# A two-layer convolution and attention kernel: opening loads reordered, one residual added in PSUM

## What was changed

Preparation: the loads that ScalarE issues keep only the weights and vectors; the second image is issued once these have landed, and the tables, biases and identity fills (`later`) follow it on SyncE's queue, ahead of the third image. Statistics of the second image, and the casts of the bias, go behind the weight preparation. `kblk` and `yw` move to the outer scope, and their fills and the window order of the first two units into the preparation, on GpSimd and ScalarE.

Attention: the first two units' projections go round four PSUM banks instead of one; only the edge columns of the output tiles are zeroed; the remaining fill for the second slot goes behind the first row maxima.

Finish: for the first image, two float32 matmuls per group with the identity times 256 add `x` to the pointwise product in PSUM, ScalarE writes the sum straight into `xr`, and VectorE takes only the statistics. The loads of images 2 and 3 move to group 8 of images 0 and 1.

```diff
+        kblk = [tile(mid, f"kblk{s}", [P, 2, HALF, UW, PIX], F16) for s in range(2)]
+        yw_hi = [tile(mid, f"yw_hi{i}", [P, UW, PIX], F16) for i in range(2)]
+        yw_lo = [tile(mid, f"yw_lo{i}", [P, UW, PIX], F16) for i in range(2)]
         gn = tile(mid, "gn", [P, B, 9], F32)
+        def windows(part, s):
+            c0 = 1 + UC * (s % 2)
+            return part[:, 1:1 + WS, c0:c0 + UC].rearrange("p r (w c) -> p w r c", w=UW)
...
-                     (ident[:], ident_d), (mask[:], mask_d), (negmask[:], negmask_d), (pick[:], pick_d),
-                     (vpool[:], vpool_d), (flip[:], flip_d),
-                     (bias_raw[:], bias_t), (bias_nraw[PIX:P], bias_n),
-                     *((q1[s][PIX:P, i, :], eyes_d) for s in range(2) for i in range(2)),
-                     *((kz_lo[s][g][PIX:P, i, :], eyes_d) for s in range(2) for g in range(2) for i in range(2)),
+                     (ident[:], ident_d),
                      (vec(BSTAT, PIX, P), b_static.rearrange("(p a) -> p a", a=1))]
...
+            later = [(mask[:], mask_d), (negmask[:], negmask_d), (pick[:], pick_d), (vpool[:], vpool_d), (flip[:], flip_d),
+                     (bias_raw[:], bias_t), (bias_nraw[PIX:P], bias_n),
+                     *((q1[s][PIX:P, i, :], eyes_d) for s in range(2) for i in range(2)),
+                     *((kz_lo[s][g][PIX:P, i, :], eyes_d) for s in range(2) for g in range(2) for i in range(2))]
...
-                for b in range(3):
-                    load_x(b)
+                load_x(0)
+                sp.wait_ge(s_w, LOADED)
+                load_x(1)
+                for dst, src in later:
+                    sp.dma_start(dst, src).then_inc(s_wb, 16)
+                load_x(2)
                 sp.wait_ge(s_ylo, 2)
                 load_x(3)
+                sp.wait_ge(s_wb, 16 * len(later))
...
+                for slot in range(2):
+                    pool.memset(kblk[slot][0:PIX], 0.0).then_inc(s_zero, 1)
+                    for g in range(2):
+                        pool.memset(kz_lo[slot][g][0:PIX], 0.0).then_inc(s_zero, 1)
+                pool.wait_ge(s_ylo, 1)
+                for s in range(2):
+                    for src, dst in ((slab_hi, yw_hi), (slab_lo, yw_lo)):
+                        pool.tensor_copy(dst[s][:].rearrange("p w (r c) -> p w r c", r=WS),
+                                         windows(src[0], s)).then_inc(s_zero, 1)
+                pool.wait_ge(s_zero, ZEROED + 18)
...
-                act.wait_ge(s_zero, ZEROED)
-                for slot in range(2):
-                    for hh in range(2):
-                        act.activation(shift[slot][hh][0:PIX, :], bias_raw[0:PIX, hh, :], ACT.Copy).then_inc(s_bias, 1)
-                act.activation(bias_q[PIX:P], bias_nraw[PIX:P], ACT.Copy).then_inc(s_bias, 1)
...
+                act.wait_ge(s_wb, 16 * len(later))
+                act.wait_ge(s_zero, ZEROED)
+                for slot in range(2):
+                    for hh in range(2):
+                        act.activation(shift[slot][hh][0:PIX, :], bias_raw[0:PIX, hh, :], ACT.Copy).then_inc(s_bias, 1)
+                act.activation(bias_q[PIX:P], bias_nraw[PIX:P], ACT.Copy).then_inc(s_bias, 1)
+                root(1)
+                act.wait_ge(s_bias, 5)
+                for slot in range(2):
+                    for hh in range(2):
+                        rows_ = bias_q[PIX:P, hh, :].rearrange("p (h i) -> p h i", h=HALF)
+                        act.activation(kblk[slot][PIX:P, hh], rows_.unsqueeze(2).to_broadcast([PIX, HALF, UW, PIX]), ACT.Copy)
+                for b in range(2, B):
...
-                moments(1)
...
-                channel_moments(1)
...
+                channel_moments(1)
+                dve.wait_ge(s_bias, 5)
+                for hh in range(2):
+                    dve.tensor_tensor(bias_lo[PIX:P, hh, :], bias_raw[0:PIX, hh, :], shift[0][hh][0:PIX, :], ALU.subtract)
                 channel_moments(2)
...
+            def projection_bank(n, g):
+                return (ps_p, ps_2[0], ps_2[1], ps_o[0])[(6 * n + g) % 4] if n < 2 else ps_p
...
-                        pe.wait_ge(s_yw, 2 * n + 2)
+                    bank_ = projection_bank(n, g)
+                    if g == 0 and n >= 2:
...
+                    back = 6 * n + g - (3 if n < 2 else 0)
+                    if n < UNITS and past(back):
+                        pe.wait_ge(s_lo, back)
...
+                pe.wait_ge(s_blank, 2 * BLANKS)
...
-                for part in (*o_t, pairs, rest):
-                    pool.memset(part[:].rearrange("p r f g -> p (r f g)"), 0.0).then_inc(s_blanked, 1)
                 for slot in range(2):
                     for g in range(2):
                         pool.memset(kz_hi[slot][g][:], 0.0).then_inc(s_blanked, 1)
-                        pool.memset(kz_lo[slot][g][0:PIX], 0.0).then_inc(s_blanked, 1)
-                for n in range(3):
-                    if n == 2:
-                        pool.wait_ge(s_proj, 7 * n - 8)
-                    for part in range(2):
-                        window_order(n, n, part)
+                    if slot == 0:
+                        for part in (*o_t, pairs, rest):
+                            pool.memset(ap(part, WS * WQ, 0, P, 0, [[WG, WS * PH], [WG - 1, 2]]), 0.0).then_inc(s_blanked, 1)
+                        pool.wait_ge(s_proj, 6)
+                        for part in range(2):
+                            window_order(2, 2, part)
...
-                def fill(slot):
-                    dve.memset(kblk[slot][0:PIX], 0.0).then_inc(s_blank, 1)
+                def fill_queries(slot):
                     for hh in range(2):
-                        dve.tensor_copy(kblk[slot][PIX:P, hh], broad(bias_q, hh)).then_inc(s_blank, 1)
                         for g in range(2):
                             dve.tensor_copy(qblk2[slot][g][PIX:P, :, hh].rearrange("p r (w i) -> p r w i", w=UW),
                                             broad_group(bias_lo, hh, g)).then_inc(s_blank, 1)
-                for n in range(2):
-                    fill(n)
-                    for g in range(GL):
-                        lo_parts(n, n, g)
-                    if n == 0:
-                        block_queries(0, 0, range(FOUR))
+                for g in range(GL):
+                    lo_parts(0, 0, g)
+                block_queries(0, 0, range(FOUR))
+                fill_queries(0)
+                for g in range(GL):
+                    lo_parts(1, 1, g)
                 for w in range(UW):
                     maxima(0, w)
                 max_operand(0, 0)
+                fill_queries(1)
...
-                load_x(2)
...
-                    if b == 1:
-                        load_x(3)
+                        if n == 8 and b < 2:
+                            load_x(b + 2)
...
-                            mm = pe.matmul(ps_w[j % 2][half, 0:GN], w[:, half], d[e][:, s], start=(i == 0), stop=(i == 2))
+                            mm = pe.matmul(ps_w[j % 2][half, 0:GN], w[:, half], d[e][:, s], start=(i == 0),
+                                           stop=(i == 2 and p > 0))
+                    if p == 0:
+                        rows_ = xr[0][:].rearrange("p (r o) -> p r o", r=H // BR)[:, :, (6 * q + j) * W:(6 * q + j + 1) * W]
+                        for half in halves:
+                            mm = pe.matmul(ps_w[j % 2][half, 0:GN].rearrange("p (k r g) -> p r g k", k=PH, r=H // BR),
+                                           scaled[:, half], rows_.rearrange("p r (g k) -> p r g k", k=PH),
+                                           start=False, stop=True)
...
+                    if p == 0:
+                        rows_ = xr[0][:].rearrange("p (r o) -> p r o", r=H // BR)[:, :, (6 * q + j) * W:(6 * q + j + 1) * W]
+                        act.activation(rows_.rearrange("p r (g k) -> p r g k", k=PH),
+                                       ps_w[j % 2][:, 0:GN].rearrange("p (k r g) -> p r g k", k=PH, r=H // BR),
+                                       ACT.Identity, bias=vec(BPW), scale=UNSCALE).then_inc(f_add, 1)
+                        return
...
+                    if p == 0:
+                        for j in groups:
+                            dve.wait_ge(f_add, 6 * q + j + 1)
+                            taken(j)
+                        return
...
+                dve.tensor_scalar(scaled[:], ident[:], WSCALE, None, ALU.mult).then_inc(f_scaled, 1)
```

More of the change, by code:

```diff
@@ L169, in build @@
             s_w = sem("weights_loaded")
+            s_wb = sem("tables_loaded")
             s_x = [sem(f"x_half_loaded{i}") for i in range(2 * B)]
@@ L318, in _ @@
                 last.then_inc(s_shi, 1)
-                for b in range(1, B):
+                act.wait_ge(s_wb, 16 * len(later))
[11 more added lines that the diff above has]
+                for b in range(2, B):
                     root(b)
@@ L346, in _ @@
```

(58 more changed lines are left out.)

## The computation

```python
x = x + L0(_gn(x))   # L0: qkv 1x1 conv, attention in 8x8 windows (16 heads of 8, position bias),
                     #     average pools of it along rows and along columns, plus a 1x1 and a 3x3 conv,
                     #     8x8 depthwise conv, scale and shift, 1x1 pointwise conv (w_pw)
x = x + L1(_gn(x))   # L1: first 64 channels: 3x3 depthwise conv with weights made from their means;
                     #     last 64: static 3x3 conv; then 1x1 fusion and bias
def _gn(v, G=32, eps=1e-05):
    g = v.reshape(B_, G, C_ // G, H_, W_)
    m = jnp.mean(g, axis=(2, 3, 4), keepdims=True)
    s = jnp.var(g, axis=(2, 3, 4), keepdims=True)
    return ((g - m) / jnp.sqrt(s + eps)).reshape(v.shape)
```

## Baseline

| | before |
|---|---|
| median of 3 runs | 2631.2 us (2627.17 to 2634.74) |
| the profiled execution | 2633.95 us |
| its span in the trace | 2632.2 us |
| PE busy | 2373.8 us (90%) |
| DVE busy | 2070.0 us (79%) |
| ACT busy | 1643.9 us (62%) |
| POOL busy | 1105.6 us (42%) |
| HBM read, written | 141.20 MB, 78.64 MB |

### Profiler output for the unedited kernel

The page is one execution under the profiler, slowest core; times in us unless marked ns, Lnnn a source line. Parts: engine busy times, 40 slices in busy tenths (PEclk is TensorE's granted clock), DMA queues, the critical chain, the costliest instruction groups (busy, mean ns, idle before and its releaser), DMA issues. The chain is left out here.

```text
span 2632.2 us, 77634 instructions
## 1 busy us (share of the span) xinstructions
PE 2373.8 (90%) x31302; PEld 1440.1 (55%) x31302; DVE 2070.0 (79%) x3776; ACT 1643.9 (62%) x3047; POOL 1105.6 (42%) x1169
## 2 busy tenths in 40 slices
PE   0279999999999999999999999997799975899899
PEld 0145555555555555555555555554466652566576
DVE  4768888888888888888888888886688857778673
ACT  1147766666667766666666766665688854555453
POOL 1225666666666666666666666665000002000000
PEclk9989999999999999999999999998899996999899
DMA  6224554455445555455444554454999967654742
GB/s 254 80 51 104 120 119 110 108 120 120 105 110 116 119 117 111 109 120 120 106 108 114 120 119 111 110 110 97 243 276 273 270 220 216 180 152 118 214 127 78
DMA packets 268389, 366.86 MB, mean 139 GB/s; under 512 B 175424, under 2 KB 226496, under 8 KB 266496
## 3 DMA queue, kind: packets, MB, share of 16 engines
q1 hardware_dynamic: 263472, 359.42, 53.8%
q10 hardware_dynamic: 4560, 2.48, 0.5%
HBM read 141.20 MB, written 78.64 MB: 84 GB/s over the span
## 5 line engine op out<-in xcount | busy, mean ns | idle before, releaser
L1008 POOL TENSOR_TENSOR p_lo<-p,p_hi 128x512 f16<-128x512 f32 x576 | 682.3, 1185 | 628.2 <-ACT p_hi L926 536.8
L925 ACT ACTIVATE p<-ps 128x512 f32<-128x512 f32 x576 | 343.9, 597 | 136.8 <-PE ps L804 130.9
L1087 DVE TENSOR_REDUCE mx<-ps 128x8 f32<-128x512 f32 x576 | 387.7, 687 | 19.3 <-PE ps L773 10.4
L926 ACT ACTIVATE p_hi<-ps 128x512 f16<-128x512 f32 x576 | 341.0, 592 | 0.0
L1586 PE MATMUL ps_y<-z,wd_hi 128*64 128x384 f16 x864 | 285.9, 331 | 11.1 <-DMA z<-zs_lo 11.1
L710 PE MATMUL ps_l<-slab_hi,wl_hi 128*128 128x384 f16 x864 | 287.9, 333 | 2.3
L712 PE MATMUL ps_l<-slab_hi,wl_lo 128*128 128x384 f16 x864 | 287.1, 332 | 0.0
L711 PE MATMUL ps_l<-slab_lo,wl_hi 128*128 128x384 f16 x864 | 287.0, 332 | 0.0
L1586 PE MATMUL ps_y<-z,ws_hi 128*64 128x384 f16 x864 | 286.0, 331 | 0.0
L1586 PE MATMUL ps_y<-z,wd_lo 128*64 128x384 f16 x864 | 285.7, 331 | 0.0
L1586 PE MATMUL ps_y<-z,ws_lo 128*64 128x384 f16 x864 | 285.5, 331 | 0.0
(11 more groups left out here) (208 smaller groups left out, 6412.6 us busy)
## 6 DMA issues: line engine op xcount, KB each, us to landing
qblk<-qblk SPq DMA_DIRECT2D x192, 384.0 KB, 5.2
attn_d<-o_t SPq DMA_DIRECT2D x48, 416.0 KB, 5.9
rest_d<-rest SPq DMA_DIRECT2D x48, 416.0 KB, 6.0
o_in<-attn_d SPq DMA_DIRECT2D x32, 624.0 KB, 8.8
r_in<-rest_d SPq DMA_DIRECT2D x32, 624.0 KB, 10.3
x_rows<-in_x SPq DMA_DIRECT2D x39, 480.0 KB, 6.2
xb<-in_x SPq DMA_DIRECT2D x8, 2304.0 KB, 17.4
kz_hi<-k_hi SPq DMA_DIRECT2D x192, 96.0 KB, 2.9
```

Source lines behind the costliest of these rows:

```text
L925: act.activation(p32[w % SLOTS][:], ps_2[w % 2][:], ACT.Exp)
L926: act.activation(p_hi[w % SLOTS][:], ps_2[w % 2][:], ACT.Exp).then_inc(s_exp, 1)
L1008: pool.tensor_tensor(p_lo[w % SLOTS][:], p32[w % SLOTS][:], p_hi[w % SLOTS][:], ALU.subtract).then_inc(s_plo, 1)
L1087: dve.tensor_reduce(mx[:, w * HALF:(w + 1) * HALF], ps_1[w % 2][:].rearrange("p (h j) -> p h j", h=HALF), AX.X, ALU.max).then_inc(s_max, 1)
```

## On the chip

Run time went down by 2.5%.

The change makes the kernel faster: 2565.5 us (2562.87 to 2565.53) against 2630.95 us (2627.17 to 2634.74) for the kernel before, medians of four runs each, ratio 0.9749 with a 95% interval of 0.9732 to 0.9766. The profiled execution of the kernel after took 2565.53 us with a span of 2563.2 us, 69.0 us less than the span before; the two medians lie 65.4 us apart, since the profiled execution of before was some 3 us above its median, so up to 3 us of the differences between these two traces may be scatter.

The account below looks back on a forecast made before the run. The prediction took the loop over the units as PE-bound and untouched, with gains only where nothing overlaps. Its terms of 21, 18, 16 and 2 us sum to 57 us, giving 2574 us, range 2554 to 2600.

Parts of the forecast that it names:

- Preparation: Before the attention block: with half the loads gone, ACT takes the root at about 24 us instead of 49; 21 us gained.
- Attention start: Last coefficient to unit loop: ready windows and fills save about 11 us, four PSUM banks shorten first projections; 18 us gained.
- Image boundaries: Finish: z placements waited 21.7 us too much beside image loads; moved loads slow depthwise rows and stores instead; 16 us net.
- First pointwise pass: Finish, first image: DVE relieved, PE gets two float32 matmuls per group; paired 37 to about 30 us, else grows; 2 us counted.
- way to a slower kernel: Float32 matmuls unpaired without full clock, pass 84 us; late images, preparation gains nothing; about 2644 us; slower given 0.03.

## Looking back

### Why the prediction was right, and where its sum was off

The measured 2565.5 us lie inside the stated 2554 to 2600 us, 8.5 us below the stated 2574 us. The main cause of the outcome is the opening: idle time of DVE and PE ahead of the loop over the units, 52.6 us of the 69.0 us between the two traces. Of these, 22.4 us came with ScalarE's earlier square root and 18.5 us with four PSUM banks in place of one. The other 11.7 us agree with the first matmul of the attention block, which starts 12.0 us sooner behind the last coefficient; that this is due to the fills and window copies moved ahead was not tested by a run of its own.

- **Preparation, forecast 21 us, measured 22.4 us.** The forecast said that DVE waited for a square root on ScalarE, which was still issuing small loads, and that with half of them gone the root would come at about 24 us. It ran at 24.43 us, and DVE's idle time ahead of the reciprocal fell from 26.61 us to 0.27 us; DVE's wait for the first rows, counted at some 4 us, took 2.77 us. The forecast put the earlier root down to the shorter list alone, and that reason was half of it: with the second image, and the tables behind it, issued at once and the list still short, the reciprocal ran at 30.97 us and the kernel took 2574.25 us; with the second image held back and all 38 loads on ScalarE it ran at 31.55 us and the kernel took 2573.64 us. So 24 us needed both measures. The forecast also called DVE packed behind the root; in the kernel before it was busy for 50.27 of the 60 us from 50 us on. There ScalarE issued until 49.2 us, ahead of a whole chain. The Trainium skill (DMA: Bandwidth & Descriptors, "Issuing engines are not separate DMA queues") says that issuing from several engines saves only the issue time of the sequencer, "usually small relative to the DMA itself". In the kernel before, single issues took up to 7.77 us, and what waited was not a transfer but the root behind the whole list.
- **Attention start, forecast 18 us, measured 30.2 us. This is the term that was mis-sized.** About 11 us were counted for windows and fills made ahead of time, and the first matmul did start 12.0 us sooner. The four PSUM banks were left with some 7 us, on the ground that part of the fills stayed in front of the loop. With one bank put back alone the stretch from the preparation's last coefficient to the loop took 18.5 us more and the kernel 2584.83 us. The trace of the kernel before had the price, in DVE's timeline of the first projections:

```profile
124.22 0.55 DVE L1052 SCALAR_TENSOR_TENSOR k_lo<-ps_p,k_hi 64x384 f16<-64x384 f32 x1 [1.40 <-ACT k_hi L902]
126.53 0.55 DVE L1052 SCALAR_TENSOR_TENSOR k_lo<-ps_p,k_hi 64x384 f16<-64x384 f32 x1 [1.76 <-ACT k_hi L902]
```

With one bank, each of twelve projection groups waits until ACT and then DVE have read the last, 2.31 us a group, against 0.96 us in the first unit with four banks. Within the two units that made 14.3 us, and 4.1 us more in the convolutions between and behind them, mostly because PE, after being idle about half of the time, ran part of them at the lower clock. The 2 us of fill behind the first row maxima did stay in front of the loop.
- **Image boundaries, forecast 16 us, measured 12.75 us.** Two placements of rows in `z` had waited 13.77 and 16.09 us behind an image load, and the loads' move took that away. The forecast took some 6 us off for depthwise rows and stores that queue behind the moved loads; in the trace two such waits for depthwise rows stand, 15.10 and 14.36 us. With the loads put back alone the kernel took 2578.25 us: compared with that, the move made the period (from group 18 of one image to group 18 of the next) across the boundary of images 1 and 2 14.9 us shorter and the first image 4.2 us shorter, and the period before, in which the moved load of image 3 now falls, 5.4 us longer. So there the move cost 5.4 us, close to what the forecast took off.
- **First pointwise pass, forecast 2 us, measured about 2 us, by luck.** From its first matmul to its last statistics the pass took 36.3 us before and 34.0 us after (34.25 us with the image loads put back). The forecast left open whether the two float32 matmuls run side by side and at the full clock; if they did, it had the pass fall from 37 to about 30 us, and it counted 2 us as a middle between that and a longer pass. The matmuls did run side by side, and at the full clock after the first two groups. Timeline of PE in the kernel after (a float32 matmul is two records):

```profile
2124.35 1.52 PE L1595 MATMUL ps_w<-xr,scaled 128*64 128x384 f32 x4
...
2126.59 1.49 PE L1595 MATMUL ps_w<-xr,scaled 128*64 128x384 f32 x4
...
2128.39 0.82 PE L1595 MATMUL ps_w<-xr,scaled 128*64 128x384 f32 x4
...
2129.52 0.82 PE L1595 MATMUL ps_w<-xr,scaled 128*64 128x384 f32 x4
```

The pairs start 2.24 us apart at first and 1.13 us from the third on. Yet the pass did not fall to 30 us: DVE's addition left the chain of waits, and loads of depthwise rows (4.18 and 4.15 us) with their splits on ACT and POOL took its place. Stretches of this pass after, and of the same pass before (columns: stretch, length, busy time and count of PE, weight loads, DVE, ACT, POOL, granted clock, DMA share, GB/s):

```profile
2123.00:2128.00 5.00, 4.58 (x22) 2.44 (x24) 0.56 (x1) 0.58 (x1) 2.60 (x2) 0.51 0.69 176
2128.00:2158.00 30.00, 26.23 (x222) 12.84 (x218) 13.42 (x24) 20.63 (x30) 14.26 (x6) 1.00 0.59 167
```

```profile
2176.00:2212.00 36.00, 24.60 (x144) 8.72 (x144) 31.63 (x47) 19.97 (x32) 16.95 (x8) 0.61 0.57 150
```

The clock granted is 0.51, about 1.2 GHz, in the first 5 us, and 1.00, 2.4 GHz, in the 30 us behind them, where PE is busy for 26.23 us; before, PE was busy for 24.60 of 36 us and was granted 0.61. So the added work went with a higher clock, and the pass did not grow. The Trainium skill (FP8 and Floating Point Precision, "TensorE Precision Notes") gives a true float32 product four passes; the trace agrees: of the 1.13 us per group three float16 pairs take 0.48 us, 0.16 us each, and the float32 pair the other 0.65 us.

The forecast's way to a slower kernel, unpaired float32 matmuls at the low clock and images that land too late, did not come about. DVE's statistics of images 1 to 3 ran without a wait for their data.

### What to carry to other kernels

An engine that issues DMAs is busy with them: look for the first compute instruction behind a list of issues, and ask who waits for it; shorten the list and keep whole tensors out of its way, as either alone got three quarters of the delay at the root back. Where a matmul's result is read by two engines before its only PSUM bank is free, multiply that round trip by the number of groups before putting a fill or a convolution in front of it. A large load moved off one wait turns up at the next transfer of the same queue, so put it where the work in hand covers it, and count what it costs there.

### What the runs showed of the hardware that was not expected

ScalarE's delay is not the sum of its causes. With the second image issued at once the reciprocal ran 6.3 us later than in the kernel after, with all 38 loads on ScalarE 6.9 us later; in the kernel before, which has neither measure, it ran 26.1 us later (50.77 us against 24.66 us). A part of this is slack: ScalarE's list was out 11.1, 11.6 and 30.9 us later, of which 4.76 us each were free, as ScalarE waited that long for DVE in the kernel after. Some 8 us are left that only both together cost.

When an issue stalls is not as plain as it looks. In the kernel after, with one image under way and a short list, ScalarE's tenth issue took 5.75 us; in the kernel before it was the eleventh, 7.77 us, against 0.45 us for most, and more stalls followed. But with all 38 loads on ScalarE and the second image held back, the last twelve issues took 0.64 us each although the second and third images had been issued from 21.72 us on. What makes an issue wait was not measured.

Two more float32 matmuls per group did not lengthen the first pointwise pass: PE, busier with them, was granted 1.00 instead of 0.61 for most of it.
